# A software pipeline over 64 graphs: writing the order of its fill and drain out apart from its loop

**Trace summary.** How to read it: one execution, slowest core, us unless ns; L and a number is a source line. 1 busy time by engine, 2 the same in 40 slices (tenths; PEclk the granted TensorE clock), 3 DMA queues, 4 the chain that set the end, 5 groups by cost and what they waited for, 6 DMA issues and landing times.

```text
span 498.2 us, 14971 instructions
## 1 busy us (share of the span) xinstructions
PE 471.5 (95%) x3428; PEld 423.6 (85%) x3428; DVE 433.4 (87%) x1885; ACT 399.8 (80%) x1476; POOL 324.8 (65%) x492
## 2 busy tenths in 40 slices
PE   4588999999999999999999999999999999999875
PEld 1366899999999999999999999999999999999853
DVE  6987898889989998999989998999989999898654
ACT  3258888888888888888888888888888888888831
POOL 3435776676766776677767766777666766776631
PEclk9999999999999999999999999999999999999996
DMA  7111111111011111111111111110111111000001
GB/s 210 45 33 34 36 56 33 56 55 57 23 54 54 54 40 46 54 54 42 34 53 54 54 33 53 54 54 30 46 54 54 54 33 53 22 24 25 21 23 42
DMA packets 29146, 23.70 MB, mean 48 GB/s; under 512 B 1976, under 2 KB 28860, under 8 KB 29120
## 3 DMA queue, kind: packets, MB, share of 16 engines
q1 hardware_dynamic: 27328, 21.44, 14.0%
q10 hardware_dynamic: 1792, 1.98, 1.5%
HBM read 14.56 MB, written 8.39 MB: 46 GB/s over the span
## 4 chain that ended last, share of the span: by engine, by line
PE 84%; issue 3%; DVE 1%; POOL 1%; ACT 1%; ACTq 0%; POOLq 0%; DVEq 0%
PE pA L913 11%; PE pY L925 6%; PE pX L886 6%; PE pY L926 6%; PE pY L927 6%; PE pX L887 6%; PE pX L888 6%; PE pC L950 5%; PE pA L906 5%; PE pF L969 3%; PE pF L970 3%; PE pF L971 3%; PE pH L958 3%; PE pZ L898 3%; PE pZ L895 3%
## 5 line engine op out<-in xcount | busy, mean ns | idle before, releaser
L437 ACT ACTIVATE L<-L,nmax 128x128 f32<-128x128 f32 x256 | 99.1, 391 | 5.0 <-DVE nmax L739 3.6
L331 POOL TENSOR_TENSOR h_lo<-h,h_hi 128x512 fp32r<-128x512 f32 x64 | 82.2, 1284 | 20.8 <-ACT h_hi L488 20.5
L347 POOL TENSOR_TENSOR P<-L,rsum 128x512 f32<-128x512 f32 x64 | 66.6, 1041 | 38.8 <-DVE rsum L745 38.7
L925 PE MATMUL pY<-w_hi,h_hi 128*128 128x258 f32 x256 | 76.2, 297 | 1.4 <-POOL h_lo L331 1.4
L926 PE MATMUL pY<-w_lo,h_hi 128*128 128x258 f32 x256 | 72.6, 284 | 0.0
L927 PE MATMUL pY<-w_hi,h_lo 128*128 128x258 f32 x256 | 72.2, 282 | 0.0
L453 ACT ACTIVATE elu_e<-pA,minus_ones 128x512 f32<-128x512 f32 x64 | 44.0, 688 | 32.0 <-PE pA L913 32.0
L913 PE MATMUL pA<-PT,xl 128*128 128x128 f32 x512 | 67.7, 275 | 0.0
L751 DVE SCALAR_TENSOR_TENSOR h<-elu_e,pA 128x512 f32<-128x512 f32 x64 | 44.0, 688 | 22.7 <-ACT elu_e L453 20.0
L913 PEld LDWEIGHTS pA<-PT,xl 128*128 128x128 f32 x512 | 62.2, 192 | 0.1
L739 DVE CUSTOM_DVE_ANT_0 L<-pZ,L 128x128 f32<-128x128 f32 x256 | 58.8, 286 | 3.1 <-ACT L L432 3.0
(11 more groups left out here) (154 smaller groups left out, 1601.4 us busy)
## 6 DMA issues: line engine op xcount, KB each, us to landing
x_all<-in_x SPq DMA_DIRECT2D x32, 256.0 KB, 2.8
out<-x_all SPq DMA_DIRECT2D x32, 256.0 KB, 2.2
adj_all<-in_adj SPq DMA_DIRECT2D x32, 128.0 KB, 2.5
x_all<-in_L_gnn_W ACTq DMA_DIRECT2D x2, 512.0 KB, 6.8
rhs<-lhs SPq DMA_DIRECT2D x64, 6.0 KB
rhs<-lhs SPq DMA_DIRECT2D x64, 1.0 KB
x_all<-in_L_gnn_weights ACTq DMA_DIRECT2D x2, 256.0 KB, 7.9
x_all<-in_L_gnn_att_src ACTq DMA_DIRECT2D x1, 128.0 KB, 7.0
```

The source lines that it names most:

```text
L331: pool.tensor_tensor(h1_lo[p][:, :, :].rearrange("p a b -> p (a b)"), h1[p][:, :], h1_hi[p][:, :, :].rearrange("p a b -> p (a b)").bitcast ...
L347: pool.tensor_tensor(P1[p][:, :, :], L1[p][:, :, :], rsum1[p][:, :].unsqueeze(2).broadcast_to([128, H, 128]), ALU.mult).then_inc(s_P1, 1)
L437: last = act.activation(L1[p][:, h, :], L1[p][:, h, :], ACT.Exp, bias=nmax1[p][:, h:h + 1], scale=-1.0, accum_out=sum1[p][:, h:h + 1])
L925: pe.matmul(pY[:, 0:C2], h1_hi[p][:, k, :], w2_hi[:, k, :], start=(k == 0), stop=False)
```

**Starting point.**

- median of 3 runs: 499.72 us (499.36 to 500.49)
- span of the profiled execution, first to last instruction: 498.2 us
- busy: TensorE (PE): 471.5 us, 95%
- busy: VectorE (DVE): 433.4 us, 87%
- busy: ScalarE (ACT): 399.8 us, 80%
- busy: GpSimd (POOL): 324.8 us, 65%
- mean granted TensorE clock: 0.992

**Reference program.**

```python
def gat_layer(x, mask, W, a_src, a_dst, bias, concat):
    B, N, _ = x.shape
    H, F = a_src.shape
    xl = (x @ W).reshape(B, N, H, F)
    asrc = jnp.einsum('bnhf,hf->bnh', xl, a_src)
    adst = jnp.einsum('bnhf,hf->bnh', xl, a_dst)
    e = jax.nn.leaky_relu(asrc[:, :, None, :] + adst[:, None, :, :], 0.2)
    e = jnp.where(mask[..., None], e, -1e9)
    attn = jax.nn.softmax(e, axis=1)
    out = jnp.einsum('bsdh,bshf->bdhf', attn, xl)
    out = out.reshape(B, N, H * F) if concat else out.mean(axis=2)
    return out + bias

# x: 64 graphs x 128 nodes x 256, float32; adj: 64 x 128 x 128, int32
h = jnp.maximum(_layernorm(x, axis=-1), 0.0)
mask = (adj > 0) | jnp.eye(N, dtype=bool)[None]
g = jax.nn.elu(gat_layer(h, mask, W1, att_src1, att_dst1, b1, concat=True))     # 4 heads of 128
x = x + gat_layer(g, mask, W2, att_src2, att_dst2, b2, concat=False)            # 1 head of 256
h = jnp.maximum(_layernorm(x, axis=-1), 0.0)
out = h + jnp.einsum('bni,doi->bno', h, weights)                                # 2 directions
out = out + jnp.take(bias, adj, axis=0).sum(axis=2)                             # label bias
x = x + out
```

**Modification.** The queues' orders ahead of and behind the loop are lists.

`pipeline` takes three lists for each of the five queues. `ramp_up` and `ramp_down` name single stages with the number of their graph, in the order in which they are issued; `steps` is the old order of the loop with its lags, without the stages that exist for graph 0 or 63 alone. On every queue the loop now runs slots 12 to 55; before, it ran from 12 to 59 on TensorE, for example, and from 16 to 59 on VectorE. Every stage still runs once for each graph, and the waits inside the stages are as before.

```diff
--- before.py
+++ after.py
@@ -49,30 +49,23 @@
     CW = 72
     TURN = 4
     AHEAD = 8
+    FULL_FROM = 12
+    FULL_TO = 56
 
     x_v = x.rearrange("g n c -> n g c")
     out_v = out.rearrange("g n c -> n g c")
     adj_v = adj.rearrange("g s d -> s g d")
 
-    def pipeline(eng, steps):
-
-        lags = [lag for _, lag in steps]
-        lo = -(-(max(lags) + 4) // TURN) * TURN
-        hi = (G + min(lags)) // TURN * TURN
-
-        def slot(t, place):
-            for stage, lag in steps:
-                g = t - lag
-                if not isinstance(g, int) or 0 <= g < G:
-                    stage(g, (place - lag) % TURN)
-
-        for t in range(min(lags), lo):
-            slot(t, t % TURN)
-        with eng.Fori(lo // TURN, hi // TURN) as turn:
+    def pipeline(eng, ramp_up, steps, ramp_down):
+
+        for stage, g in ramp_up:
+            stage(g, g % TURN)
+        with eng.Fori(FULL_FROM // TURN, FULL_TO // TURN) as turn:
             for place in range(TURN):
-                slot(TURN * turn + place, place)
-        for t in range(hi, G + max(lags)):
-            slot(t, t % TURN)
+                for stage, lag in steps:
+                    stage(TURN * turn + place - lag, (place - lag) % TURN)
+        for stage, g in ramp_down:
...
-            pipeline(sp, [(store, 7), (spread_src2, 3), (spread_src1, -1), (load, -6)])
+            pipeline(sp,
+                     [(load, 0), (load, 2), (load, 4), (spread_src1, 0), (load, 6), (spread_src1, 1),
+                      (spread_src1, 2), (spread_src1, 3), (spread_src2, 0), (load, 8), (spread_src1, 4),
+                      (load, 10), (spread_src2, 1), (spread_src1, 5), (spread_src2, 2), (spread_src1, 6),
...
+                      (spread_src1, 12), (store, 3)],
+                     [(store, 7), (spread_src2, 3), (spread_src1, -1), (load, -6)],
+                     [(spread_src2, 53), (spread_src1, 57), (load, 62), (spread_src2, 54), (spread_src1, 58),
...
-            pipeline(pool, [(inverse_std1, -3), (low_w1, -2), (mask_off_diagonal, -2), (add_bias2, 1), (low_w2, -1), (inverse_std2, 4), (normalise1, 0), (normalise2, 3), (split_h1, 1)])
+            pipeline(pool,
+                     [(inverse_std1, 0), (mask_off_diagonal, 0), (low_w1, 0), (low_w2, 0), (inverse_std1, 2),
...
+                     [(inverse_std1, -3), (mask_off_diagonal, -2), (add_bias2, 1), (inverse_std2, 4),
+                      (normalise1, 0), (normalise2, 3), (split_h1, 1)],
+                     [(add_bias2, 55), (add_bias2, 56), (normalise1, 56), (inverse_std2, 52), (normalise2, 53),
...
-            pipeline(act, [(high_w1, -4), (copy_b1, -4), (exp1, 1), (relu_h, -1), (elu_exp, 2), (score_rows2, 3), (exp2, 4), (no_edges, -4), (score_rows1, -1), (high_w2, -2), (high_h1, 2), (extra1, 0), (copy_PT2, 4), (features2, 3), (copy_PT1, 1), (place_label_rows, 4), (relu_h2, 5), (extra2, 3)])
+            pipeline(act,
+                     [(high_w1, 0), (relu_h, 0), (no_edges, 0), (no_edges, 1), (no_edges, 2), (high_w2, 0),
...
+                     [(exp1, 1), (relu_h, -1), (elu_exp, 2), (score_rows2, 3), (exp2, 4), (no_edges, -4),
+                      (score_rows1, -1), (high_h1, 2), (extra1, 0), (copy_PT2, 4), (features2, 3), (copy_PT1, 1),
+                      (relu_h2, 5), (extra2, 3)],
+                     [(exp1, 55), (elu_exp, 54), (exp2, 52), (features2, 53), (relu_h, 57), (extra1, 56),
...
-            pipeline(dve, [(features1, 1), (sum_w3, 0), (recip1, 1), (low_h, -1), (largest_labels, 6), (largest_of_rows, 6), (weigh_w2_dst, 0), (count1, 0), (count2, 3), (elu_max, 2), (recip2, 4), (stats1, -4), (weigh_w2_src, -1), (weigh_w1_src, -2), (layer_norm2, 5), (release1, -4), (low_rows1, -1), (aggregate1, -4), (residual2, 6), (leaky1, 0), (release2, 4), (layer_norm1, -2), (residual1, 4), (label_terms, 3), (take_off_excess, 1), (split_w3, 0), (low_h2, 5), (stats2, 4), (leaky2, 3), (aggregate2, 4), (high_scores2, 2), (weigh_w1_dst, -2), (zero_counts, 2), (low_scores2, 2), (largest_label, 9)])
+            pipeline(dve,
+                     [(stats1, 0), (stats1, 1), (stats1, 2), (aggregate1, 1), (stats1, 3), (weigh_w1_src, 0),
+                      (layer_norm1, 0), (layer_norm1, 1), (weigh_w1_dst, 0), (low_h, 0), (sum_w3, 0),
+                      (low_rows1, 0), (weigh_w2_src, 0), (low_h, 1), (weigh_w2_dst, 0), (aggregate1, 3),
+                      (low_rows1, 1), (leaky1, 0), (features1, 0), (layer_norm1, 2), (stats1, 4), (split_w3, 0),
+                      (recip1, 0), (low_h, 2), (stats1, 5), (layer_norm1, 3), (features1, 1), (aggregate1, 5),
...
+                     [(features1, 1), (recip1, 1), (low_h, -1), (largest_labels, 6), (count1, 0), (count2, 3),
+                      (elu_max, 2), (recip2, 4), (stats1, -4), (layer_norm2, 5), (release1, -4), (low_rows1, -1),
+                      (aggregate1, -4), (residual2, 6), (leaky1, 0), (release2, 4), (layer_norm1, -2),
+                      (residual1, 4), (low_h2, 5), (stats2, 4), (leaky2, 3), (aggregate2, 4), (high_scores2, 2),
+                      (zero_counts, 2), (low_scores2, 2)],
+                     [(features1, 55), (recip1, 55), (stats1, 60), (elu_max, 54), (stats1, 61), (low_h, 57),
...
+                      (layer_norm2, 60), (release2, 59), (residual1, 61), (low_h2, 60), (count2, 61),
+                      (residual2, 59), (leaky2, 62), (stats2, 61), (high_scores2, 63), (recip2, 62),
+                      (zero_counts, 63), (low_scores2, 63), (aggregate2, 61), (release2, 60), (layer_norm2, 61),
...
-            pipeline(pe, [(spread_b1, -1), (transpose_P1, 2), (transpose_h2, 6), (attend2, 5), (sum_w2, 1), (scores2, 4), (project2, 3), (transpose_h, -1), (transpose_w3, 0), (attend1, 2), (transpose_scores2, 3), (scores1, 0), (convolve, 6), (score_terms1, -1), (project1, 0), (transpose_P2, 4), (gather_top_label, 8)])
+            pipeline(pe,
+                     [(transpose_h, 0), (spread_b1, 0), (score_terms1, 0), (transpose_h, 1), (scores1, 0),
+                      (project1, 0), (transpose_w3, 0), (score_terms1, 1), (sum_w2, 0), (transpose_h, 2),
+                      (project1, 1), (scores1, 1), (score_terms1, 2), (transpose_P1, 0), (transpose_h, 3),
+                      (attend1, 0), (scores1, 2), (score_terms1, 3), (transpose_P1, 1), (project1, 2),
...
+                     [(transpose_P1, 2), (transpose_h2, 6), (attend2, 5), (scores2, 4), (project2, 3),
+                      (transpose_h, -1), (attend1, 2), (transpose_scores2, 3), (scores1, 0), (convolve, 6),
+                      (score_terms1, -1), (project1, 0), (transpose_P2, 4)],
+                     [(transpose_P1, 54), (transpose_h2, 50), (scores2, 52), (attend2, 51), (project2, 53),
...
+                      (project2, 59), (transpose_h, 63), (attend1, 60), (transpose_P2, 58), (convolve, 56),
+                      (transpose_scores2, 59), (scores1, 62), (score_terms1, 63), (attend2, 58),
+                      (transpose_P1, 61), (project1, 62), (scores2, 59), (attend1, 61), (project2, 60),
+                      (transpose_h2, 57), (scores1, 63), (project1, 63), (transpose_scores2, 60),
+                      (transpose_P2, 59), (transpose_P1, 62), (convolve, 57), (attend2, 59), (attend1, 62),
+                      (scores2, 60), (transpose_h2, 58), (project2, 61), (convolve, 58), (transpose_P1, 63),
+                      (transpose_scores2, 61), (transpose_h2, 59), (transpose_P2, 60), (attend1, 63),
+                      (attend2, 60), (project2, 62), (scores2, 61), (convolve, 59), (transpose_scores2, 62),
+                      (transpose_P2, 61), (attend2, 61), (transpose_h2, 60), (scores2, 62), (project2, 63),
+                      (convolve, 60), (transpose_scores2, 63), (transpose_P2, 62), (attend2, 62),
+                      (transpose_h2, 61), (gather_top_label, 63), (scores2, 63), (convolve, 61),
+                      (transpose_h2, 62), (transpose_P2, 63), (attend2, 63), (convolve, 62), (transpose_h2, 63),
+                      (convolve, 63)])
```

More of the change, by code:

```diff
@@ L383, in low_w2 @@
                                    ALU.subtract).then_inc(s_w2lo, 1)
[L385 removed]
+            pipeline(pool,
+                     [(inverse_std1, 0), (mask_off_diagonal, 0), (low_w1, 0), (low_w2, 0), (inverse_std1, 2),
+                      (mask_off_diagonal, 2), (normalise1, 0), (inverse_std1, 4), (normalise1, 1), (add_bias2, 0),
+                      (split_h1, 0), (mask_off_diagonal, 4), (add_bias2, 1), (normalise1, 2), (split_h1, 1),
+                      (inverse_std1, 6), (mask_off_diagonal, 6), (add_bias2, 2), (add_bias2, 3), (normalise2, 0),
+                      (add_bias2, 4), (normalise1, 3), (split_h1, 2), (add_bias2, 5), (inverse_std2, 0),
+                      (normalise1, 4), (normalise2, 1), (split_h1, 3), (inverse_std1, 8), (add_bias2, 6),
+                      (mask_off_diagonal, 8), (normalise2, 2), (inverse_std2, 1), (normalise1, 5), (split_h1, 4),
```

(164 more changed lines are left out.)

47 lines of the change are left out of this document (added).

**Outcome.** Change in run time: +0.59%.

The kernel became slower: 502.43 us (501.29 to 503.09, 4 runs) against 499.54 us (499.24 to 500.49, 4 runs), a ratio of 1.0059 with a 95% interval of 1.0044 to 1.0074, or 2.9 us. 490.7 us was forecast.

What follows compares the result with a forecast made beforehand. TensorE was taken to bound the kernel once the pipeline is full, so only fill and drain could gain: 5 + 4 = 9 us, from 499.7 to 490.7 us, in a range of 484.0 to 498.5 us.

Steps and rivals of the forecast that it cites:

- a change of the fill passes to the end one for one: Full pipeline: TensorE has no idle time mid-loop, 756 matmuls per 100 us, so any earlier start returns fully at the end.
- the fill would give back 5 us: Ahead of the loop: half of TensorE's 10.0 us idle in the second 10 us and 30 to 40 us returns.
- the drain would give back 4 us: Behind the loop: bringing graph 63's scores and projection forward wins some two thirds of TensorE's 6.55 us idle.
- The other side that was named: Fixed orders stop engines at queue heads; TensorE's 10.0 us fill idle grows by half, drain gives nothing: 504.7 us; slower 0.11.

**Why the prediction was wrong.**

The forecast was 490.7 us, faster: 5 us gained in the fill, the part ahead of the loop, and 4 us in the drain, the part behind it. The kernel took 502.43 against 499.54 us, 0.59% slower. The fill's term had the wrong sign, and the drain gave 1.5 us instead of 4.

**The main cause.** The new lists moved GpSimd's two subtractions that make the low parts of the weights (2.34 and 2.18 us) onto two short VectorE casts of the attention columns. The casts grew from 0.18 and 0.17 to 2.23 and 2.14 us, and the first graph's features stand behind them. GpSimd's first subtraction had started in time at 9.56 us; with the mask ahead of it, which waits for ScalarE, it started at 14.47 us. Both directions were shown. Moving the two subtractions away in the new kernel, in GpSimd's list alone, took it from a ratio to the kernel before of 1.0059 to 0.9976, 4 us; in the profiled executions 2.3 us of that show in the loop, and at the end the last projection's matmuls ran at the full clock, 0.12 instead of 0.21 us apart. Putting the subtractions onto the casts in the otherwise old kernel made that one slower by 0.40% and its loop late by 2.26 us, so some 2.3 of the new kernel's 3.34 us lie in the casts.

**That a change of the fill passes to the end one for one: right.** Counted from VectorE's first product of the attention weights, the new kernel was late by 3.34 us at graph 12 and by 3.34 us at graph 50, with the same 7.0 us per graph. The new fill with the old drain was 0.66%, or 3.3 us, slower than the kernel before.

**That the fill would give back 5 us, half of TensorE's idle time in two windows: wrong, in sign too. This is the step that failed.** The loop began 3.34 us later. The prediction saw that VectorE was busy for 9.75 us of one of these windows and took half off for it, but no row gave the half, and it put at nothing what moving a stage can do to an instruction on another engine: the two casts took 4.0 us more, and TensorE's idle time in the first 100 us rose from 16.1 to 19.0 us. With the subtractions moved off the casts it fell to 13.9 us, so the order did win idle time, 2.2 us, but not 5. Even then the loop was 1.0 us later than before, not earlier, as TensorE's matmuls took longer. What makes that rest is open: in that execution TensorE's granted clock was 0.50 from 36 to 38 us, and the matmuls that began between 36 and 40 us took 1.4 us more than the same ones before; two normalisations on VectorE were also held up by 0.7 us together.

**That the drain would give back 4 us: right in direction, too large.** With the fill left as it was, the new drain gave 1.5 us (0.8 to 2.2). The forecast took 4 of TensorE's 6.55 us of idle time in two windows as winnable, and no row gave that share. The new order did bring the last graph, 63, forward: its second projection's input was complete 2.9 us earlier against the loop, but the projection then stood 2.2 us behind items of graphs 60 to 62 on TensorE. With the projection put ahead of three of them the profiled execution ended 1.15 us later, counted from graph 50, as VectorE's next step for it stood behind graph 61's residual, and the time did not improve (502.71 us). So in the drain one queue's list can be held up by another's.

**The other side that was named** (every engine stops at the head of its queue, 504.7 us, slower with chance 0.11) had the sign and a part of the mechanism. GpSimd did stop at the head of its queue, 3.78 us at the mask, and this put its subtractions onto the casts. But what TensorE lost, 5.1 instead of 2.8 us of waiting for the first low part, it lost because an instruction ahead of that part on VectorE took twelve times as long, which the prediction did not name; and the drain gave something, not nothing.

**What to carry to other kernels.**

Before reordering a fill, see which engine is busy while the bottleneck idles: the idle time is not all there to be won, and what a list chooses is mainly what comes first. When a GpSimd list moves, lay its long instructions over VectorE's timeline, because a cast, a product of two SBUF tiles or a tensor_scalar operation may wait for the rest of one (a cast here took 2.14 instead of 0.17 us). Such a wait shows as a longer instruction, not as idle time, so compare the duration of the same instruction in both traces before the waits. Count from a point in the program and not from the start, so that the landing of a load drops out.

**What the runs showed of the hardware.**

- A VectorE cast of 8 or 16 float32 elements per partition waits for the rest of a GpSimd subtraction that began earlier, and the wait is counted as busy: 2.14 and 2.23 us instead of 0.17. By the Trainium skill (SBUF — State Buffer, "Who interferes with whom") VectorE and GpSimd share a pair of ports, a cast can run in a mode that takes it, and the one that issues first holds the pair for its whole instruction while the other is blocked. The trace agrees: the casts ended within 0.03 us of the subtractions.
- Products of two float32 SBUF tiles are held up too: 2.84 us beside a GpSimd subtraction, 1.22 us without one. A reduction of 1024 elements was not: 1.22 us with the subtraction running over all of it. The Trainium skill (SBUF — State Buffer, "Who interferes with whom") says both: an instruction with two SBUF inputs contends with a GpSimd instruction that reads SBUF, and a reduction never does on trn2. The traces agree.
- Between two subtractions one of the short casts slipped in at 16.76 us and the next one was caught: the loss per hit is what is left of the GpSimd instruction, 1.23 us where a cast came 1.14 us into one of 2.34 us.
- TensorE's granted clock fell to the lower level (1.2 GHz, 0.50 in the rows) in the sparse end of every profile, where the engine had idled 1.6 to 2.8 of the 4 us before, and, with GpSimd's subtractions moved away, once within the fill, from 35.8 to 39.2 us, with 1.46 us idle from 32 to 36 us; the kernel before idled 1.02 us in the same four without a fall, so what sets it stays open. The last projection's matmuls then stood 0.21 us apart instead of 0.12.
- The rows give the clock as 1.00 from the start, but the 512-column matmuls of graph 0's first projection stood 0.43 us apart at 23 to 25 us in the kernel before, and those of graph 1, at 31 us, 0.23.
